# Gathering four groups ahead of a repair test, and similarities over 128 rows beside zeros

### What is the reference?

```python
q = (x @ Wq).reshape(b, n, HEADS, DIM) * DIM ** (-0.5)
kv_scores, indices = _pk(x, Wq_pk, pk_keys)        # top 16 of 64 x 64 key sums, softmax
ind = indices + offsets[None, None, :, None]
k = jnp.einsum('bnhk,bnhkd->bnhd', kv_scores, keys_table[ind])
v = jnp.einsum('bnhk,bnhkd->bnhd', kv_scores, values_table[ind])
sim = jnp.einsum('bihd,bjhd->bhij', q, k)
sim = jnp.where(causal, sim, neg)
attn = jax.nn.softmax(sim, axis=-1)
out = jnp.einsum('bhij,bjhd->bhid', attn, v)
...
return out @ Wo
```

### Which lines change?

GpSimd fetches LEAD = 4 groups of the next row before it reads the flags. The repair's gathers go to the place of the attention probabilities instead of the third slot. Each similarity runs over 128 rows, the keys of two heads, against queries that hold zeros in the other head's 64 rows; a second query buffer holds the odd heads, and ScalarE writes each projected pair in two halves. To make room, the top-16 search replaces its largest eight in place, after it has looked up their places.

```diff
+LEAD = SLOTS + 1
...
+        repair_rows = work[:, 11264:13312].rearrange("x (s d) -> x s d", s=TOP)
...
-        sides_rest = work[:, 14336:15360].rearrange("x (s h k) -> x s h k", s=SIDES, h=H)
+        qt_second = [work[:, 14336:15360].rearrange("x (g n) -> x g n", g=2), None]
...
-        cand_rest = sb("cand_rest", [P, H, NC_])
...
+        qt_second[1] = sb("qt_second", [P, 2, N])
...
-                            gathered[:, SLOTS - 1, s, :], None, keysvals[:, :],
+                            repair_rows[:, s, :], None, keysvals[:, :],
...
             def row(k, more):
-                for n in range(SLOTS - 1, GROUPS):
+                for n in range(LEAD, GROUPS):
                     gather(k, n)
                 if more:
-                    for n in range(SLOTS - 1):
+                    for n in range(LEAD):
                         gather(k.plus(1), n)
                 repair(pool, k, repaired, repair_head)
 
-            for n in range(SLOTS - 1):
+            for n in range(LEAD):
                 gather(Row(0), n)
...
-                half = slice((h % 2) * E, (h % 2 + 1) * E)
+                queries = qt[:, h // 2] if h % 2 == 0 else qt_second[h // 4][:, h // 2 % 2]
...
-                nc.tensor.matmul(ps[:, SIM, 0:w], qt[half, h // 2, b * P:w], kt[half, k.odd, h // 2, 0:w],
+                nc.tensor.matmul(ps[:, SIM, 0:w], queries[:, b * P:w], kt[:, k.odd, h // 2, 0:w],
                                  start=True, stop=False)
...
-                nc.scalar.mul(qt[:, g, :], ps[:, MISC, :], float(E) ** -0.5).then_inc(c_q_sb, 1)
+                nc.scalar.mul(qt[0:E, g, :], ps[0:E, MISC, :], float(E) ** -0.5)
+                nc.scalar.mul(qt_second[g // 2][E:P, g % 2, :], ps[E:P, MISC, :], float(E) ** -0.5
+                              ).then_inc(c_q_sb, 1)
...
-                elif n in (2, 3):
-                    if n == 2:
-                        drain()
-                    replace(side[n - 2], sides_rest, top, sides)
-                elif n == 4:
+                elif n == 2:
+                    drain()
                     for s in range(SIDES):
                         for g in range(nc_):
-                            last = nc.vector.max_index(top_at[:, s, g, 0:8], top[:, s, coded + g, 0:8],
-                                                       sides[:, s, coded + g, :])
-                    if repaired is None:
-                        last.then_inc(c_side_used, 1)
+                            nc.vector.max_index(top_at[:, s, g, 0:8], top[:, s, coded + g, 0:8],
+                                                sides[:, s, coded + g, :])
+                elif n in (3, 4):
+                    replace(side[n - 3], sides, top, sides)
...
-                got = gathered[:, SLOTS - 1]
+                got = repair_rows
```

More of the change, by code:

```diff
@@ L302, in build @@
         ln_kept = sem("ln_kept")
+        queries_zero = sem("queries_zero")
         c_t_ps = sem("c_t_ps")
@@ L719, in _ @@
             pe.wait_ge(done_b, 2)
+            pe.wait_ge(queries_zero, 1)
             misc_out = []
@@ L1426, in _ @@
             token_rstds(PARTS - 1)
+            nc.vector.memset(qt[E:P], 0.0)
+            for half in qt_second:
+                nc.vector.memset(half[0:E], 0.0)
+            drain().then_inc(queries_zero, 1)
             drain().then_inc(c_mm, 2 * PIECE)
@@ L1469, in choose @@
                     for s, h in side[n - 5]:
-                        nc.vector.max(top[:, s, h, 8:16], sides_rest[:, s, h, :])
+                        nc.vector.max(top[:, s, h, 8:16], sides[:, s, h, :])
                 elif n == 7:
@@ L1474, in choose @@
                         for g in range(nc_):
-                            nc.vector.max_index(top_at[:, s, g, 8:16], top[:, s, coded + g, 8:16],
-                                                sides_rest[:, s, coded + g, :])
+                            last = nc.vector.max_index(top_at[:, s, g, 8:16], top[:, s, coded + g, 8:16],
+                                                       sides[:, s, coded + g, :])
+                    if repaired is None:
+                        last.then_inc(c_side_used, 1)
                 elif n == 8:
@@ L1498, in choose @@
                     drain()
-                    replace([(h,) for h in range(first, H)], cand_rest, best, cand)
-                elif n == 13:
                     for g in range(nc_):
                         nc.vector.max_index(best_at[:, g, 0:8], best[:, coded + g, 0:8], cand[:, coded + g, :])
+                    replace([(h,) for h in range(first, H)], cand, best, cand)
+                elif n == 13:
                     drain()
                     for h in range(first, H):
-                        nc.vector.max(best[:, h, 8:16], cand_rest[:, h, :])
+                        nc.vector.max(best[:, h, 8:16], cand[:, h, :])
                 elif n == 14:
@@ L1508, in choose @@
                     for g in range(nc_):
-                        nc.vector.max_index(best_at[:, g, 8:16], best[:, coded + g, 8:16], cand_rest[:, coded + g, :])
+                        nc.vector.max_index(best_at[:, g, 8:16], best[:, coded + g, 8:16], cand[:, coded + g, :])
                     if repaired is None:
```

### Where does the old version spend its time?

How to read it: one execution, slowest core, us unless ns; L and a number is a source line. 1 busy time by engine, 2 the same in 40 slices (tenths; PEclk the granted TensorE clock), 3 DMA queues, 4 the chain that set the end, 5 groups by cost and what they waited for, 6 DMA issues and landing times.

```text
span 10592.1 us, 172780 instructions
## 1 busy us (share of the span) xinstructions
PE 9074.5 (86%) x31892; PEld 4642.3 (44%) x31892; DVE 8596.6 (81%) x31218; ACT 6894.2 (65%) x16950; POOL 7231.4 (68%) x6271
## 2 busy tenths in 40 slices
PE   3563799999999999999999999999999999998499
PEld 3452344444444444444444444444444444444245
DVE  6536888888888888888888888888888888888573
ACT  1111677777777777777777777777777777776375
POOL 2102677777777777777777777777777777776673
PEclk6555899999999999999999999999999999999797
DMA  1001555555555555555555555555555555554352
GB/s 46 20 0 44 132 129 128 127 125 131 129 128 127 126 131 130 120 130 126 128 126 126 128 131 126 131 127 124 127 128 127 126 128 124 133 129 113 84 128 61
DMA packets 759321, 1213.67 MB, mean 115 GB/s; under 512 B 154608, under 2 KB 556208, under 8 KB 758160
## 3 DMA queue, kind: packets, MB, share of 16 engines
q1 hardware_dynamic: 531856, 781.31, 31.1%
q0 software_dynamic: 198656, 407.24, 16.2%
q10 hardware_dynamic: 27648, 12.60, 0.7%
HBM read 1124.78 MB, written 75.83 MB: 113 GB/s over the span
## 4 chain that ended last, share of the span: by engine, by line
PE 34%; DVE 24%; POOL 15%; issue 11%; DVEq 9%; ACT 4%; DMA 2%; ACTq 0%; POOLq 0%; SPq 0%
POOL arena L588 14%; PE ps L809 14%; DVE arena L1603 5%; PE ps L853 4%; PE ps L791 4%; DVE arena L1437 2%; PE ps L878 2%; DVEq L1539 2%; DVE onehot L1532 2%; DVE arena L1584 2%; PE ps L866 2%; DVE onehot L1541 2%; DMA arena<-keysvals,rows 1%; DVE arena L1586 1%; DVE neg_max L1688 1%
## 5 line engine op out<-in xcount | busy, mean ns | idle before, releaser
L588 POOL DMA_INDIRECT arena<-keysvals,rows x6144 | 7072.0, 1151 | 2264.3 <-issue 2039.3
L809 PE MATMUL ps<-arena,table 128*128 128x512 f32 x10240 | 5473.9, 616 | 20.3 <-DVE arena L1603 8.8
L1109 ACT ACTIVATE arena<-ps 128x512 f32<-128x512 f32 x5120 | 3082.2, 603 | 1573.7 <-PE ps L791 1535.8
L1603 DVE SCALAR_TENSOR_TENSOR arena<-arena 128x1024 f32<-128x1024 f32 x2560 | 3114.1, 1218 | 293.4 <-ACT arena L1109 278.5
L1120 ACT ACTIVATE arena<-arena,weight 128x128 f32<-128x128 f32 x6144 | 2707.7, 504 | 510.4 <-DMA arena<-keysvals,rows 401.6
L809 PEld LDWEIGHTS ps<-arena,table 128*128 128x128 f32 x10240 | 2020.0, 198 | 1171.6 <-issue 995.2
L791 PE MATMUL ps<-cells,pick 120*128 120x512 bf16 x5120 | 2020.0, 395 | 389.4 <-ACT arena L1109 364.9
L791 PEld LDWEIGHTS ps<-cells,pick 120*128 120x128 bf16 x5120 | 568.8, 111 | 1276.2 <-issue 1260.6
L853 PE MATMUL ps<-arena 64*128 64x128 f32 (+3 forms) x2048 | 893.0, 519 | 209.4 <-ACT arena L1154 205.9
L878 PEld LDWEIGHTS ps<-arena 128*128 128x128 f32 x5120 | 770.3, 201 | 521.7 <-issue 521.7
L1688 DVE TENSOR_REDUCE neg_max<-ps 128x1 f32<-128x128 f32 (+3 forms) x1024 | 497.3, 486 | 494.5 <-PE ps L855 489.1
(11 more groups left out here) (205 smaller groups left out, 8754.9 us busy)
## 6 DMA issues: line engine op xcount, KB each, us to landing
table<-tables SPq DMA_DIRECT2D x640, 512.0 KB
cells<-split_i SPq DMA_DIRECT2D x320, 768.0 KB
arena<-keysvals,rows POOLq DMA_INDIRECT x6144
cells<-split_j SPq DMA_DIRECT2D x960, 64.0 KB
rsum_wide<-rsums SPq DMA_DIRECT2D x160, 256.0 KB
split_i<-parts SPq DMA_DIRECT2D x320, 96.0 KB
split_j<-parts SPq DMA_DIRECT2D x160, 192.0 KB
arena<-x SPq DMA_DIRECT2D x32, 512.0 KB, 3.8
```

The source lines that it names most:

```text
L588: pool.indirect_dma_start(gathered[:, n % SLOTS, s, :], None, keysvals[:, :], bass.IndirectOffsetOnAxis(ap=rows[:, k.odd, b, at:at + 1], a ...
L809: nc.tensor.matmul(ps[:, bank, :], table[:, n % 2, c % PIECE, :], ring[:, c // SEL % RING, c % SEL, :], start=(c % CH == 0), stop=(c % CH ...
L1109: nc.scalar.activation(ring[:, c // SEL % RING, c % SEL, :], ps[:, U + c % 2, :], ACT.Exp).then_inc(c_expo, 1)
L1603: nc.vector.scalar_tensor_tensor(out=e, in0=e, scalar=1.0, in1=e, op0=ALU.is_ge, op1=ALU.mult, accum_out=dense_sum[:, m:m + 1]).then_inc(c ...
```

### How fast was the old version?

| | |
|---|---|
| median of 3 runs | 10563.5 us (10551.47 to 10582.28) |
| profiled execution, its own time | 10593.97 us |
| its span | 10592.1 us |
| mean granted TensorE clock | 0.904 |
| TensorE matmul busy | 9074.5 us (86%) |
| VectorE busy | 8596.6 us (81%) |
| GpSimd busy | 7231.4 us (68%) |
| ScalarE busy | 6894.2 us (65%) |
| weighing of gathered rows (L1120) | 2707.7 us, 6144 instructions |
| repair gathers (L571) | 60.4 us, 64 instructions |

### Faster or slower?

Faster: a run takes 3.0% less time than it did.

The changed kernel takes 10250.15 us (median of 4 runs, 10247.7 to 10258.75), beside 10567.31 us for the kernel before in the same comparison: a ratio of 0.9702, with a 95% interval of 0.9685 to 0.9718. The profiled execution has a span of 10247.3 us, 344.8 us less than before, and a mean granted TensorE clock of 0.923 (0.904 before). The profiled execution of the kernel before took 10593.97 us, 27 us more than that kernel's median, so differences between the two profiles are that much larger than the 317 us between the medians.

The account below looks back on a forecast made before the run. The prediction took GpSimd's gather stream, with a stall at the repair test, to bound the steady part: 10563.5 - 264 (stall) - 20 (similarities) + 10 (half copies) = 10290 us, range 10190 to 10430.

Parts of the forecast that it names:

- three quarters of that go, 264 us in all: GpSimd at the repair test: of 11.6 us stall a row, 8.5 us counted as saved, 264 us over 31 row boundaries.
- ScalarE's wait for gathered rows (13.0 us a row) and TensorE's for ScalarE (11.0): Waits on ScalarE and TensorE, 269.4 and 227.7 us in the window, taken as showing that GpSimd's stall reaches the end.
- TensorE has nearly the same floor, 279.6 us: TensorE's row: 290.6 less 11.0 us waiting for ScalarE, a reason to count only three quarters of the stall.
- The similarities save 20 us, mostly hidden behind GpSimd: Similarities over 128 rows on TensorE: cheaper matmuls, at most 74 us, mostly hidden behind GpSimd; 20 us taken.
- Its ceiling of 74 us: Most the 128-row similarities could save: at most 0.075 us times 32 a row times 31.
- ScalarE's half copies cost 10 us: ScalarE's eight half copies instead of four: at most 4 x 0.603 us a row, on an engine with slack; 10 us added.
- Slower, because the stall only moves into the wait for a free slot: GpSimd's slot wait takes the stall, ScalarE's 2.4 us a row joins the chain: 10638 us; slower by over 0.3%: 0.05.
- the likeliest case: The whole kernel's predicted time, 10290 us, with 0.88 for faster by over 0.3%.

### Why was the prediction right, and where its account was not?

The main cause: the kernel before went round a loop through both GpSimd and TensorE. The flags let GpSimd gather; one to four groups later ScalarE stood waiting for gathered rows, and TensorE behind it; TensorE's steps from there set the time of the next flags. One row took 290.6 us that way. Each half of the change takes away most of what this loop costs, and together they leave GpSimd's gather stream as the bound, at 280.1 us a row. The time fell from 10567.31 to 10250.15 us, 3.0%; four groups ahead without the wide similarities gave 10325.69 us, the wide similarities with two groups ahead 10329.62 us, both 2.3%. The halves do not add up, because with either one alone a row is already down to 281.2 or 282.4 us, close to the 280.1 us that both leave.

In the row of the kernel before whose stall ends at 5126.98 us, ScalarE waits for the first group after the flags and again for the fourth, and TensorE waits behind the first:

```profile
5153.82 0.80 ACT L1120 ACTIVATE arena<-arena,weight 128x128 f32<-128x128 f32 x2 [5.78 <-DMA arena<-keysvals,rows]
5230.61 0.80 ACT L1120 ACTIVATE arena<-arena,weight 128x128 f32<-128x128 f32 x2 [4.85 <-DMA arena<-keysvals,rows]
5155.19 0.38 PE L791 MATMUL ps<-cells,pick 120*128 120x512 bf16 x1 [3.12 <-ACT arena L1109]
```

The wait costs more than its length, for TensorE comes back from it at a lower clock. Windows around it in the kernel before (length, busy time of PE, PEld, DVE, ACT, POOL, then the granted clock, DMA share and GB/s):

```profile
5148.00:5152.00 4.00, 4.00 (x15) 1.97 (x14) 4.00 (x30) 0.04 (x1) 3.39 (x3) 1.00 0.20 51
5152.00:5156.00 4.00, 0.88 (x4) 0.41 (x3) 3.90 (x24) 2.18 (x7) 3.08 (x4) 0.98 0.18 51
5156.00:5160.00 4.00, 3.74 (x8) 1.75 (x8) 2.41 (x13) 3.42 (x12) 2.96 (x4) 0.50 0.21 53
5160.00:5164.00 4.00, 4.00 (x10) 1.67 (x9) 3.44 (x17) 2.79 (x10) 3.20 (x3) 0.66 0.18 38
```

A row has 160 exponentials on ScalarE, and cut into twenty stretches of eight they show where moving the groups shortened it (means over 24 rows of the two traces). In the fourth stretch, where ScalarE begins to weigh the first group after the flags, a row takes 5.1 us less (13.83 instead of 18.96 us), and the granted clock there rose from 0.83 to 0.995. In the fourteenth it takes 1.7 us less, with the clock up from 0.86 to 0.94. How much of this is the wait itself and how much the clock was not run apart. VectorE's new order in the top-16 search is in both of the runs with one half of the change and was never run alone; the twelve stretches in which TensorE has its full clock (0.995 or more) in both kernels take 161.9 us before and 162.5 after, so that order saves nothing that shows there.

Four bounds of a row: the loop, 290.6 us (the kernel before); TensorE's and VectorE's chain with 64-row similarities, 280.0 us (the groups moved and a sixteenth of the gathers left out; with all gathers 281.2, where GpSimd is as full); the gather stream, 280.1 us (both halves); and the chain with 128-row similarities, 276.4 us (both halves, with a sixteenth of the gathers left out).

Point by point:

- *GpSimd's stream bounds the row, and 11.6 us of stall stand beside it; three quarters of that go, 264 us in all.* The size was right: moving the groups without the wide similarities took 248 us off its comparison's 10573.71 us, and its rows are 9.4 us shorter. The model was not. The stall was no fixed addend. With a sixteenth of the gathers left out of the old kernel, a row lost 5.3 us and not 17.5, while GpSimd's longest stall grew from 14.3 to 24.3 us; with the wide similarities alone the longest shrank to 4.8 us. It is the time by which GpSimd was ahead of the flags at the row's end.
- *ScalarE's wait for gathered rows (13.0 us a row) and TensorE's for ScalarE (11.0) show that the stall reaches the end.* Their size does not show it. After the change they are 306.0 and 214.2 us in 21.42 rows, 14.3 and 10.0 us a row, and the stall is gone; with the groups moved and the similarities narrow they fell to 4.0 and 5.4 us, and the row is longer. The chain of waits would have shown it: GpSimd's gathers and TensorE's matmuls stood in it in turn.
- *TensorE has nearly the same floor, 279.6 us.* Close to the 280.0 us measured with 64-row similarities and a sixteenth of the gathers left out, and this is why counting three quarters of the stall was enough. But it was luck: the figure was the row less TensorE's wait for ScalarE, 11.0 us, and 10.0 us of that wait are still there in the changed kernel.
- *The similarities save 20 us, mostly hidden behind GpSimd.* This is the term that was mis-sized. Its ceiling of 74 us counted 32 matmuls a row at 0.075 us each; the trace has 64, so the same sum gives 149 us. On top of the four groups ahead they saved 75 us (10325.69 to 10250.15). In the profiles, which lie 63.7 us apart, 30.6 us of that lie in the tail after the last gather (155.4 to 124.8 us), which the sum did not contain and where nothing hides them, and 34.3 us between the first and the last gather. With two groups ahead, and beside VectorE's new order, they saved 244 us (10573.71 to 10329.62).
- *ScalarE's half copies cost 10 us.* They were never run alone; whatever they cost is inside the 75 us.
- *Slower, because the stall only moves into the wait for a free slot.* It did not: that wait fell from 101.0 to 0.9 us in 6000 us.

So the time, 40 us below the likeliest case, was right with two errors: an addend where there was a loop, and a tail left out. That the three quarters came out near 248 us owes something to luck, since the loop behind them was not seen. How the 34.3 us in the rows divide between the shorter matmuls and the weight loads was not run apart.

What the narrow similarity cost shows in the weight loads. Here are TensorE's matmuls and then its weight loads (PEld) around one 64-row similarity of the kernel before (start and duration in us):

```profile
5147.16 1.02 PE L809 MATMUL ps<-arena,table 128*128 128x512 f32 x2
5148.12 0.48 PE L853 MATMUL ps<-arena 64*128 64x128 f32 x2
```

```profile
5148.11 0.29 PEld L853 LDWEIGHTS ps<-arena 64*128 64x128 f32 x2 [0.76 <-issue]
```

And around a 128-row one of the changed kernel:

```profile
5147.40 1.02 PE L816 MATMUL ps<-arena,table 128*128 128x512 f32 x2
5148.26 0.81 PE L860 MATMUL ps<-arena 128*128 128x384 f32 x2
```

```profile
5147.84 0.19 PEld L860 LDWEIGHTS ps<-arena 128*128 128x128 f32 x1 [0.24 <-issue]
```

Before, the load begins at 5148.11, as the dense pair ends (5148.18); after, it begins 0.58 us before the pair's end (5148.42), under the running matmul. From the start of the pair to the start of the similarity it is 0.96 us before and 0.86 after. It is so throughout: of the similarities that follow a dense matmul at once from 3000 to 9000 us, the load begins 0.07 us before that matmul's end in the median of 561 in the kernel before, and 0.59 us before it in the median of 550 in the changed one. The Trainium skill states a rule that bears on this in TensorEngine Tiling (Array Packing), section Key Properties: a change of tiling mode drains TensorE. If a 64-row similarity among 128-row matmuls is such a change, it has to wait for the array to empty, and the trace agrees in that its load starts only as the matmul before it ends. What it costs fits: with a sixteenth of the gathers left out the row's chain is 3.6 us longer with the narrow ones at the same granted clock of 0.98, 0.11 us for each of the 32 similarities; how much of that is the drain was not run apart.

### What carries over to other kernels?

Two engines that release each other once per iteration form a loop whose time is a part of each, and a stall in it belongs to neither: before adding a stall to a stream, see whether the chain of waits stays on one engine or alternates, and price the change by the bound that comes next, not by the stall. A fetch that runs ahead of a rare test should cover the test's lateness with work already allowed; one group of some 23 us was enough for a stall of at most 14.3. And price the undisturbed head and tail of a pipelined kernel by themselves, since nothing hides work there.

### What did the runs show of the hardware that was not expected?

The tail after the last gather became 32.0 us shorter, and the 64 shorter matmul records of one row explain about 5 us of it (an estimate, at 0.075 us each): the granted TensorE clock changed there too. Windows in the last row's attention (length, busy time of PE, PEld, DVE, ACT, POOL, then the granted clock, DMA share and GB/s), the kernel before, then the four groups ahead with narrow similarities, then the changed kernel:

```profile
10510.00:10550.00 40.00, 39.30 (x131) 26.23 (x131) 7.12 (x14) 11.66 (x34) 0.00 (x0) 0.50 0.01 1
10550.00:10592.00 42.00, 37.70 (x134) 27.37 (x134) 6.25 (x12) 9.19 (x21) 0.00 (x0) 0.50 0.01 2
```

```profile
10229.00:10269.00 40.00, 39.30 (x131) 26.06 (x131) 7.39 (x14) 10.69 (x31) 0.00 (x0) 0.50 0.01 1
10269.00:10311.00 42.00, 37.61 (x141) 27.14 (x140) 6.39 (x12) 10.44 (x24) 0.00 (x0) 0.54 0.01 2
```

```profile
10167.00:10207.00 40.00, 32.35 (x173) 25.65 (x174) 9.66 (x23) 14.56 (x51) 0.00 (x0) 0.75 0.01 2
10207.00:10247.00 40.00, 29.83 (x188) 22.70 (x187) 9.08 (x17) 14.71 (x36) 0.00 (x0) 0.93 0.01 3
```

With 64-row similarities TensorE was shown busy for 39.30 of 40 us and was granted 0.50, the lower level of 1.2 GHz; with 128-row ones it was busy for 32.35 and 29.83 us of 40 and was granted 0.75 and 0.93, a mix of both levels and mostly 2.4 GHz at the end. That this comes with the similarities and not with the gathers is shown by the middle run, and by the wide similarities with two groups ahead, whose last two windows have 0.75 and 0.93 as well. Inside the rows the similarities play no such part: from 3000 to 9000 us the granted clock was 0.97 in the changed kernel and 0.98 with the narrow similarities and four groups ahead. There it was 0.95 in the kernel before and rose when the groups were moved: in the loop TensorE fell to 0.50 after its wait of 3.12 us behind ScalarE. What of the narrow kernels' tail keeps the clock low was not tried further.
